# A macaron transformer layer: other load order, first norms, chunk 0, warm-ups, branch hints and weight layout

### Which function is being tuned?

```python
# x: (16, 512, 256) f32; HIDDEN = 768; gate, up, down weights are int32 in -127..127
def ffn(x):
    h = silu(x @ (w_gate / 127).T) * (x @ (w_up / 127).T)
    return h @ (w_down / 127).T

def attn(x):
    q, k, v = x @ wq.T + bq, x @ wk.T + bk, x @ wv.T + bv
    q, k = rope(q), rope(k)
    return softmax(q @ k.T / 16) @ v

x = x + 0.5 * ffn(layernorm(x))
x = x + attn(layernorm(x))
x = x + 0.5 * ffn(layernorm(x))
```

### What does the change do?

The loads come in another order, and a gate and up block `w_gate_up[h]` and each of the query, key and value weights is one contiguous block in HBM. Before, each of the 128 partitions of a block lay in a row with the same partition's parts of the other blocks. ScalarE converts one gate and up block instead of four before the first turned norm, and the others between chunks. The norms of the second batch stand earlier in the lists. Chunk 0, which goes in two halves of 256 tokens, now runs the high part of gate and up for one half, then for the other, and the low parts last. The warm-up transposes are steps of `PLAN` (28 and 4, before 22). The branch at the end of the program has a hint, set at its start.

```diff
 PLAN = steps_of("""
-    norm 0 0, norm 0 1, chunk 0, chunk 1, chunk 2, norm 1 0, chunk 3, chunk 4, norm 1 1, chunk 5, chunk 6, down 0 0,
+    warm 28, norm 0 0, warm 4, norm 0 1, chunk 0, chunk 1, norm 1 0, chunk 2, chunk 3, chunk 4, norm 1 1, chunk 5, chunk 6, down 0 0,
...
     "scalar": steps_of("""
-    gate_up_weight_hi 0, gate_up_weight_hi 1, gate_up_weight_hi 2, gate_up_weight_hi 3, norm_hi 0 0, norm_hi 0 1,
-    tanh 0, gate_up_weight_hi 4, tanh 1, hidden_hi 0, gate_up_weight_hi 5, down_weight_hi 0, tanh 2,
-    down_weight_hi 1, qkv_weight_hi 0, tanh 3, hidden_hi 1, down_weight_hi 2, tanh 4, norm_hi 1 0, hidden_hi 2,
+    gate_up_weight_hi 0, norm_hi 0 0, norm_hi 0 1, gate_up_weight_hi 1, tanh 0, gate_up_weight_hi 2, tanh 1,
+    hidden_hi 0, gate_up_weight_hi 3, norm_hi 1 0, tanh 2, hidden_hi 1, gate_up_weight_hi 4, tanh 3, hidden_hi 2,
+    gate_up_weight_hi 5, down_weight_hi 0, tanh 4, down_weight_hi 1, qkv_weight_hi 0, down_weight_hi 2,
...
     "vector": steps_of("""
     statistics 0 0, statistics 0 1, normalise_early 0 0, normalise_early 0 1, norm_lo 0 0, norm_lo 0 1,
-    statistics 1 0, silu 0, hidden 0, normalise_early 1 0, silu 1, statistics 1 1, hidden 1, silu 2, hidden 2,
-    silu 3, normalise_early 1 1, hidden 3, silu 4, norm_lo 1 0, hidden 4, norm_lo 1 1, silu 5, hidden 5, silu 6,
+    statistics 1 0, silu 0, hidden 0, normalise_early 1 0, silu 1, hidden 1, statistics 1 1, silu 2, hidden 2,
+    norm_lo 1 0, silu 3, normalise_early 1 1, hidden 3, silu 4, hidden 4, norm_lo 1 1, silu 5, hidden 5, silu 6,
...
-        def both_runs(eng, program):
-
+        def both_runs(eng, name, program):
+
+            at_start = eng.mark_branch_hint_location()
             program(0)
 
             eng.wait_ge(out_taken, OUTS[("flag",)] + 1)
             wide = eng.value_load(wide_flag[0:1, 0:1], min_val=0, max_val=1)
-            with eng.If(wide > 0):
+            eng.br_lt(wide, 1, on_true=f"{name}_done", on_false=f"{name}_general").branch_hint(at_start)
+            with nc.body(f"{name}_general"):
 
                 eng.wait_ge(stored, 16 * len(STORES))
                 program(1)
+            nc.switch_bb(f"{name}_done")
...
-                sp.dma_start(gate_up_int[:, h], w_gate_up[:, h]).then_inc(gate_up_loaded[h], 16)
+                sp.dma_start(gate_up_int[:, h], w_gate_up[h]).then_inc(gate_up_loaded[h], 16)
 
             def load_all():
                 load_x(0, 0)
+                load_x(0, 1)
                 load_gate_up(0)
-                load_x(0, 1)
-                for h in range(1, CHUNKS):
-                    load_gate_up(h)
+                load_gate_up(1)
                 load_x(1, 0)
+                load_gate_up(2)
+                load_gate_up(3)
                 load_x(1, 1)
+                load_gate_up(4)
+                load_gate_up(5)
                 sp.dma_start(down_int, w_down).then_inc(down_loaded, 16)
                 for w in range(3):
-                    sp.dma_start(qkv_raw[w], w_qkv[:, w]).then_inc(qkv_loaded[w], 16)
+                    sp.dma_start(qkv_raw[w], w_qkv[w]).then_inc(qkv_loaded[w], 16)
...
+                    sides = ((GATE, gate_ps, gate_ready, silu_ready), (UP, up_ps, up_ready, hid_ready))
+                    for halves in parts:
+                        tokens = tokens_of(halves)
+                        for w, ps, ready, taken in sides:
...
                             if h == 0 and w == GATE:
                                 wait(turned_hi, TURNS["norm", n, halves[-1]] + 1, len(TURNS))
-                            products(ps[m % 2][:, tokens], with_hi, last=False)
-                            if h == 0 and w == GATE:
-                                wait(turned_lo, TURNS["norm", n, halves[-1]] + 1, len(TURNS))
-                            last = products(ps[m % 2][:, tokens], with_lo, first=False)
-                        last.then_inc(ready, 1)
+                            products(ps[m % 2][:, tokens], with_hi(h, w, n, tokens), last=False)
+                            if m > 0:
+                                with_lo(m, w, ps, ready, halves)
+                        if m == 0:
+
+                            for w, ps, ready, taken in sides:
+                                with_lo(m, w, ps, ready, halves)
...
+                def warm(count):
+                    for _ in range(count if run == 0 else 0):
+                        nc.tensor.transpose(gate_ps[1][:, 0:P], ident[:], ident[:])
```

More of the change, by code:

```diff
@@ L192 @@
 NORMALISED_BY_VECTOR = [0, 1, 3]
-WARM_UPS = 22
 HALF_NORMS, SCORES = 2 * NORMS, BATCHES * TILES
@@ L434, in _ @@
             make_constants()
-            both_runs(pool, program)
+            both_runs(pool, "gpsimd", program)
         @block.scalar
@@ L542, in program @@
                         does[kind](*at)
-            both_runs(act, program)
+            both_runs(act, "scalar", program)
         @block.vector
@@ L694, in program @@
                         does[kind](*at)
-            both_runs(dve, program)
+            both_runs(dve, "vector", program)
         @block.tensor
@@ L728, in norm_turn, with with_hi, with_lo @@
                     last.then_inc(turned, 1)
+                def with_hi(h, w, n, tokens):
+                    return [(part[:, h, w, c], xt_hi[n % 3][:, c, tokens])
+                            for c in range(DC) for part in (gate_up_hi, gate_up_lo)[:ffn_passes - 1]]
+                def with_lo(m, w, ps, ready, halves):
+                    stream, h = stream_of(m), hidden_of(m)
+                    n, tokens = NORM_OF_STREAM[stream], tokens_of(halves)
+                    if h == 0 and w == GATE:
+                        wait(turned_lo, TURNS["norm", n, halves[-1]] + 1, len(TURNS))
+                    last = products(ps[m % 2][:, tokens], [(gate_up_hi[:, h, w, c], xt_lo[n % 3][:, c, tokens]) for c in range(DC)], first=False)
+                    if halves[-1] == halves_of(m)[-1]:
+                        last.then_inc(ready, 1)
                 def chunk(m):
@@ new lines, in chunk @@
+                    for halves in parts:
+                        tokens = tokens_of(halves)
+                        for w, ps, ready, taken in sides:
+                            if halves == parts[0]:
+                                reuse(taken, m - 1, CHUNK_STEPS)
+                                if m == 2 * CHUNKS + 1:
+                                    wait(qk_taken, 4 * BATCHES, 4 * BATCHES)
+                                if h < 2:
+                                    reuse(out_taken, earlier_in_bank(("chunk", m), f"{('gate', 'up')[w]}{m % 2}", OUTS), len(OUTS))
@@ L864, in flag @@
                     nc.tensor.matmul(out_ps[0:1, 0:1], too_large_any[:], ones[:], start=True, stop=True).then_inc(out_ready, 1)
+                def warm(count):
+                    for _ in range(count if run == 0 else 0):
+                        nc.tensor.transpose(gate_ps[1][:, 0:P], ident[:], ident[:])
                 if run:
                     pe.wait_ge(weight_lo_ready, 2)
-                does = {"norm": norm_turn, "chunk": chunk, "down": down, "project": project, "values": values, "score": score,
+                does = {"warm": warm, "norm": norm_turn, "chunk": chunk, "down": down, "project": project, "values": values, "score": score,
                         "prob": prob_turn, "weigh": weigh, "flag": flag}
@@ L875, in _ @@
             pe.wait_ge(made, 4)
-            for _ in range(WARM_UPS):
-                nc.tensor.transpose(gate_ps[1][:, 0:P], ident[:], ident[:])
-            both_runs(pe, program)
+            both_runs(pe, "tensor", program)
 def rope_tables():
@@ L895 @@
     x = np.ascontiguousarray(L0_attn_x)
-    gate_up = np.stack([np.asarray(w).reshape(CHUNKS, P, DC, P).transpose(3, 0, 2, 1) for w in (L0_ffn_w_gate, L0_ffn_w_up)], axis=2)
+    gate_up = np.stack([np.asarray(w).reshape(CHUNKS, P, DC, P).transpose(0, 3, 2, 1) for w in (L0_ffn_w_gate, L0_ffn_w_up)], axis=2)
     down = np.asarray(L0_ffn_w_down).reshape(D, CHUNKS, P).transpose(2, 1, 0)
@@ L902 @@
     shared = {
-        "gate_up": gate_up, "down": down, "qkv": np.stack([*qk, v], axis=1),
+        "gate_up": gate_up, "down": down, "qkv": np.stack([*qk, v]),
         "b_qk": np.stack([np.asarray(b).reshape(P, DC) for b in (L0_attn_wq_b, L0_attn_wk_b)]),
```

### What did one profiled run look like?

One profiled execution on the slowest core, in us unless ns is written; L12 is line 12 of the kernel. 1 busy time (PEld: TensorE's weight loads), 2 busy tenths in 40 slices (PEclk: granted clock), 3 DMA queues, 4 the chain that ended last, 5 costly groups with the idle time before them and its releaser, 6 DMA issues.

```text
span 139.2 us, 2280 instructions; the slowest of 8 cores (135.7 to 139.2 us)
## 1 busy us (share of the span) xinstructions
PE 126.0 (91%) x784; PEld 110.9 (80%) x784; DVE 99.0 (71%) x249; ACT 70.3 (51%) x139; POOL 67.1 (48%) x77
## 2 busy tenths in 40 slices
PE   5535999998999999999999889999999999999970
PEld 5523988768888889977888769888898999999970
DVE  0373678966788796798889597759788648888530
ACT  3134378989459903415553146536735631887300
POOL 2220107685979985971522726731329301367510
PEclk9965599999999999999999999999999999999997
DMA  3799940000000000000000000000000000300022
GB/s 110 162 275 359 320 168 0 0 7 0 0 0 2 0 5 0 0 0 0 5 0 2 0 2 0 5 0 0 0 0 0 0 5 0 151 0 7 0 82 82
DMA packets 3183, 6.09 MB, mean 44 GB/s; under 512 B 608, under 2 KB 992, under 8 KB 3168
## 3 DMA queue, kind: packets, MB, share of 16 engines
q1 hardware_dynamic: 3168, 5.90, 13.4%
HBM read 4.85 MB, written 1.05 MB: 42 GB/s over the span
## 4 chain that ended last, share of the span: by engine, by line


## 5 line engine op out<-in xcount | busy, mean ns | idle before, releaser
L405 POOL TENSOR_TENSOR hid_lo<-hid,hid_hi 128x512 fp32r<-128x512 f32 (+1 forms) x30 | 31.7, 1072 | 20.8 <-ACT hid_hi L487 20.8
L393 POOL TENSOR_TENSOR rstd<-var_eps,minus_half 128x2 f32<-128x2 f32 x12 | 9.4, 785 | 35.0 <-DVE var_eps L577 35.0
L478 ACT ACTIVATE gated<-gate_ps 128x512 f32<-128x512 f32 (+1 forms) x30 | 15.3, 509 | 15.0 <-PE gate_ps L703 14.8
L607 DVE SCALAR_TENSOR_TENSOR gated<-gated,gate_ps 128x512 f32<-128x512 f32 (+1 forms) x30 | 17.3, 577 | 7.2 <-ACT gated L478 6.8
L703 PE MATMUL gate_ps<-xt_hi,gate_up_hi 128*128 128x512 f32 (+1 forms) x62 | 17.9, 372 | 1.6 <-ACT xt_hi L470 1.6
L616 DVE TENSOR_TENSOR hid<-gated,up_ps 128x512 f32<-128x512 f32 (+1 forms) x30 | 17.4, 578 | 1.1 <-PE up_ps L703 0.5
L703 PE MATMUL gate_ps<-xt_lo,gate_up_hi 128*128 128x512 f32 (+1 forms) x62 | 17.3, 362 | 0.2 <-DVE xt_lo L600 0.2
L703 PE MATMUL up_ps<-xt_hi,gate_up_hi 128*128 128x512 f32 (+1 forms) x62 | 16.7, 352 | 0.0
L703 PE MATMUL up_ps<-xt_lo,gate_up_hi 128*128 128x512 f32 (+1 forms) x62 | 16.7, 351 | 0.0
L487 ACT ACTIVATE hid_hi<-hid 128x512 fp32r<-128x512 f32 (+1 forms) x30 | 15.9, 541 | 1.3 <-DVE hid L616 1.1
L571 DVE BATCH_NORM_STATS2 bn<-resid 128x6 f32<-128x256 f32 x24 | 9.0, 417 | 6.6 <-DMA resid<-x 6.4
(11 more groups left out here) (130 smaller groups left out, 330.0 us busy)
## 6 DMA issues: line engine op xcount, KB each, us to landing
gate_up_int<-gate_up SPq DMA_DIRECT2D x6, 256.0 KB, 7.8
resid<-x SPq DMA_DIRECT2D x4, 256.0 KB, 6.9
turned_qk<-down SPq DMA_DIRECT2D x1, 768.0 KB, 9.7
cross<-qkv SPq DMA_DIRECT2D x2, 256.0 KB, 10.0
rope_sb<-rope SPq DMA_DIRECT2D x1, 512.0 KB, 9.3
out<-resid SPq DMA_DIRECT2D x1, 512.0 KB, 2.7
prob<-qkv SPq DMA_DIRECT2D x1, 256.0 KB, 10.3
out<-resid SPq DMA_DIRECT2D x1, 256.0 KB, 2.7
```

Source lines behind the costliest of these rows:

```text
L393: nc.gpsimd.tensor_tensor(rstd[:, half], var_eps[:, half], minus_half[:], ALU.pow).then_inc(rstd_ready, 1)
L405: nc.gpsimd.tensor_tensor(hid_tile(hid_lo, m), hid[:, m % 3, tokens], hid_tile(hid_hi, m).bitcast(F32), ALU.subtract).then_inc(hid_lo_read ...
L478: nc.scalar.activation(gated[:, m % 2, tokens], gate_ps[m % 2][:, tokens], ACT.Tanh, scale=0.5 * WEIGHT_SCALE).then_inc(tanh_ready, 1)
L607: nc.vector.scalar_tensor_tensor(gated[:, m % 2, tokens], gated[:, m % 2, tokens], 1.0, gate_ps[m % 2][:, tokens], ALU.add, ALU.mult).then ...
```

### How long did it take before?

| | before |
|---|---|
| median of 3 runs (lowest to highest) | 140.73 us (140.38 to 140.75) |
| profiled execution | 141.03 us |
| its span on the slowest core | 139.2 us (cores: 135.7 to 139.2) |
| PE busy | 126.0 us (91%) |
| DVE busy | 99.0 us (71%) |
| ACT busy | 70.3 us (51%) |
| POOL busy | 67.1 us (48%) |
| HBM read | 4.85 MB |
| mean granted clock of the cores | 0.957 to 0.987 |

### What was predicted before the run?

It took the start as bound by loads and ScalarE's order of work, with TensorE and VectorE nearly full afterwards. 140.73 - 3.9 (earlier first product) - 0.6 (kept clock) gave 136.2 us, range 134.2 to 138.4.

### Faster or slower?

Faster: a run takes 2.8% less time than it did.

The changed kernel took 136.56 us (median of 4 runs, 136.31 to 137.19) beside 140.56 us for the kernel before on the same chip (140.31 to 140.75). The ratio is 0.9723, with a 95% interval of 0.9684 to 0.9763: about 3.9 us less. Each ratio is against the kernel before on the same chip.

The account below looks back on a forecast made before the run.

Parts of the forecast that it names:

- Its two terms: At the start: first product of chunk 0 earlier, 3.9 us; kept TensorE clock, 0.6 us let through of 2.7.
- ScalarE's wait for three weight blocks: Ahead of the first turned norm: the change removes this wait, the conversions only move; part of the 3.9 us.
- The first product moves by 3.9 us: Chunk 0's first product starts at about 8.9 instead of 12.78, 3.9 us less.
- The prediction's sum of 4.5 us: Whole kernel: 3.9 us from the earlier first product and 0.6 us from the clock, taken off 140.73 us.
- the clock's 2.7 us: TensorE in 12.78 to 20: slow clock costs about 1.1 + 1.6 us of matmul work; busy VectorE lets 0.6 through.
- The 28 warm-ups, it said, keep the clock at 2.4 GHz: TensorE's start: warm-ups last to about 6.6, first transposes follow closely, so the clock should stay at 2.4 GHz.
- It gave nothing to the blocks in HBM and to the hints: Weight loads and final branch: no gain, since loads still queue and the last store sets the end.

### Why was the prediction right, and which of its steps were not?

The forecast of 136.2 us (134.2 to 138.4) for a measured 136.56 us held. Its two terms were off in opposite ways on the mean of the cores, so that the sum came this close is in part luck, and its account of the cause was half right.

**Main cause.** The kernel got faster mainly because x is loaded ahead of weights that are not needed yet: the second half of the first batch's x second in the queue, and the second batch's x between the weight blocks. With the load order of before put back, all else changed, the kernel was 1.1% faster than before instead of 2.8%, so with the new lists the load order carries about 2.4 of the 3.9 us. The two moves of x were not run apart. With only the orders of loads and steps changed the kernel took 137.63 us beside 140.71, 3.2 of the 3.9 us. Load order and step order work together: a list that asks for x early pays only if x is there. Part of what the load order brings is a kept clock (with the old load order it was at 0.55 to 0.76 in 10 to 15 or in 15 to 20 us on six of the eight cores), so these shares and that of the clock below overlap and do not add up.

**What is removed, it said, is ScalarE's wait for three weight blocks.** The wait was real, but it covered another. With only ScalarE's list changed the kernel gained 0.8 us, and ScalarE then waited 5.14 us, on core 0, for a turned norm whose x came at 8.12. The first product moved from 11.5 to 10.7 on the mean of the cores, and to 9.1 and 8.6 only in the two traces with the loads moved too. In the trace before, on the core that the prediction read, the turned norm was ready at 10.20 and the last conversion at 12.15, so that the blocks alone held the start up by 1.95 us. The prediction moved both x and the blocks and counted one shift of 3.9 us, but named only the wait for the blocks as what it removes.

**The first product moves by 3.9 us, it said.** On the slowest cores of the two traces it was 12.78 to 8.54, 4.2 us. On the mean of the eight cores it was 11.5 to 8.6, 2.9 us. The prediction read its rows on the core that was slowest before, whose start was the latest of the eight, and the core that is slowest after need not be the same. From 4.86 and 7.55, the times at which loads were used before, it placed the first block at 7.55 and had the conversion and one norm_hi behind it set the start. On three cores the first product did come 1.26 us behind the start of the conversion, as these two take; on the other five it came 1.5 to 2.2 us behind it. On the slowest core the block was there at 6.68, and the turned norm came last. The prediction's sum of 4.5 us stood against 3.9 measured.

**VectorE, it said, lets only 0.6 us of the clock's 2.7 us through.** This term was somewhat too small. Between the first product and the first down product the changed kernel is 0.8 us shorter on the mean of the cores (16.8 to 16.0 us) and 1.3 us on the slowest (17.3 to 16.0), though other steps moved within that stretch too. With extra warm-ups alone in the kernel before, the first product stayed where it was, this stretch shrank by 1.4 us on the mean and the kernel gained 1.2 us. The reason given fits: VectorE is busy 4.97 of 5 us in 15 to 20 after the change, and TensorE waits for it for 0.79 us at 20.52.

**The 28 warm-ups, it said, keep the clock at 2.4 GHz.** It was kept, on all eight cores. But 22 warm-ups did so too on seven of the eight once x came early; the eighth, whose x came at 6.90, left TensorE idle for 2.57 us and was the slowest, at 135.9 us. The warm-ups also took longer than it said, which had them end at about 6.6: they ended at 6.2 to 7.8, at 7.33 on the slowest core, where they held back the transposes of an x that was normalised at 6.34 and ScalarE waited 0.49 us for them. What that costs in the kernel's time was not measured. The Trainium skill, page "TensorE: Matmul & The Clock Gate", section "What's actually happening", calls the throttled state the default and says that activity releases it. The traces agree that an idle TensorE loses the clock: four transposes took 1.12 us behind that wait and 0.60 us where the warm-ups ran up to them.

**The overlooked term.** The prediction said nothing of where the second batch's x comes in the queue. In the trace of the changed kernel with the old load order VectorE waited for it until 12.50 ahead of silu 0, TensorE stood idle for 2.09 us, and the clock was 0.69 in 15 to 20. With only ScalarE's list changed, the same wait left 0.2 us at silu 0 of the 0.8 us won at the first product.

**It gave nothing to the blocks in HBM and to the hints.** Right for both: 136.61 us with the old layout and 136.51 us without hints, beside 136.56. For the hints the reason was incomplete. They shorten the tail behind VectorE's last instruction from 3.6 us or more to 2.6 to 2.9 us, but on five of the eight cores only. On the slowest core the tail was 4.56 us, against 3.71 on the slowest core before, which gives back 0.85 of the 5.55 us by which VectorE's work ended earlier there. By the Trainium skill, page "Runtime: NRT & Kernel Launch", section "Instruction fetch mechanics", a taken branch to a target that is not already fetched stalls until it is. That fits a tail that a hint shortens, but no run here shows which fetch ends it on the other cores.

**Still open.** Orders alone stop 0.7 us short of the change, which the intervals of the two ratios (0.9726 to 0.9824 and 0.9684 to 0.9763) do not keep apart. If the 0.7 us is real, the layout and the hints account for none of it, as taking each away left the time as it was, which leaves the added warm-ups and the new order of chunk 0. The clock fell on five cores in the trace with the orders alone, and on one where chunk 0 was new and the warm-ups were still 22. This may point at chunk 0, whose new order has not been run by itself; but the first weight block was also used 0.7 us later in the trace with the orders alone (7.7 against 7.0 on the mean), and TensorE stood idle behind it, for 1.06 us on core 0. The load order without the new step lists was not run either.

### What carries over to other kernels?

When an engine waits for one load, look which wait comes next in the same chain before giving the whole idle time to the first: removing it alone brought 0.8 of 3.9 us here. Load in the order in which the engines' lists ask, small inputs that gate everything ahead of weights for later, and remember that an early step placed ahead of a critical one turns a late load into a stall of all engines. Where the slowest core sets the time, read the start on all cores, and size warm-ups for the core whose load is late, knowing that they hold back real work on a core whose load is early.

### What did the hardware show that was not expected?

- The same load reaches different cores, and different runs, at very different times. In the kernel before, the second half of x was used at 5.4 to 7.6 us on the eight cores of one run. In two other kernels with the same order of loads it was 5.6 to 8.3. In the changed kernel it was 4.5 to 4.9 on seven cores and 5.97 on one.
- The granted clock reads 1.00 in 0 to 5 us on every core of every trace, but the 28 warm-ups took 5.71 us on the changed kernel's core 1, 204 ns each, and the four transposes behind them 0.60 us, 150 ns each. The warm-ups seem to start at a lower rate than the one the profile shows. The Trainium skill, page "TensorE: Matmul & The Clock Gate", section "What's actually happening", has the throttled state as the default; the durations fit that, and the 1.00 of the profile does not.
- Short idle times did not decide the clock alone. In the run with orders alone core 0 was idle for 1.06 us ahead of chunk 0 and fell to 0.66 in 10 to 15 us; with 22 warm-ups in the changed kernel core 0 was idle for 1.49 us ahead of its transposes and stayed at 1.00.
